# Another order for TensorE's last units of attention in a macaron block

## What was changed

Three places change. On GpSimd, sequence A's power for the attention norm comes before the clear of `q_rows` and no longer after it. On TensorE, the order of the last nine units is another: `weighted(GROUPS - 2, 1)` comes first, both halves of most units stand together, the transposes of `attn` and the projection of A are at other places, and the last `shifted` comes before `weighted(GROUPS - 1, 1)`. Near the end, A's last block of `ffn_out` comes before and no longer after the transposes of B's normalised rows. No operation is added or removed.

```diff
--- before.py
+++ after.py
@@ -340,8 +340,8 @@
             e.wait_ge(b2_halved, 1)
             add_row(A, b2_half[:, :], first)
             add_row(B, b2_half[:, :], first)
+            inverse_std(A, att)
             clear_rows(A, q_rows, slice(1, NG))
-            inverse_std(A, att)
             for g in range(NG, GROUPS - 1):
                 clear_rows(B, k_rows, slice(g, g + 1))
             inverse_std(B, att)
@@ -921,34 +921,37 @@
                 shifted(u, 0)
                 shifted(u, 1)
 
-            shifted_pair(UNITS - 9)
+            weighted(GROUPS - 2, 1)
+            shifted(UNITS - 9, 0)
+            shifted(UNITS - 9, 1)
             shifted(UNITS - 8, 0)
-            weighted(GROUPS - 2, 1)
+            shifted(UNITS - 8, 1)
             e.wait_ge(s_used, len(taken))
             e.wait_ge(m_low, LAST_PAIR + 1)
             e.transpose(s_pair[0][0:2 * PARTS * T, 1, 0:P], m_stage[:, LAST_PAIR % 2, :].bitcast(F32), ident[:, :])\
                 .then_inc(last_max_turned, 1)
-            shifted(UNITS - 8, 1)
+            turn_attn(A, s_pair[0][:, 0, :])
             shifted(UNITS - 7, 0)
-            turn_attn(A, s_pair[0][:, 0, :])
             shifted(UNITS - 7, 1)
+            weighted(GROUPS - 2, 2)
             shifted(UNITS - 6, 0)
-            weighted(GROUPS - 2, 2)
             shifted(UNITS - 6, 1)
+            weighted(GROUPS - 2, 3)
             shifted(UNITS - 5, 0)
-            weighted(GROUPS - 2, 3)
             shifted(UNITS - 5, 1)
+            shifted(UNITS - 4, 0)
             e.wait_ge(last_max_out, 1)
             project_out(A, s_pair[0][:, 1, :])
-            shifted_pair(UNITS - 4)
+            shifted(UNITS - 4, 1)
+            shifted(UNITS - 3, 0)
+            shifted(UNITS - 3, 1)
+            shifted(UNITS - 2, 0)
             turn_o(GROUPS - 2, s_pair[0][:, 0, :])
-            shifted_pair(UNITS - 3)
-            shifted(UNITS - 2, 0)
             weighted(GROUPS - 1, 0)
             shifted(UNITS - 2, 1)
             shifted(UNITS - 1, 0)
+            shifted(UNITS - 1, 1)
             weighted(GROUPS - 1, 1)
-            shifted(UNITS - 1, 1)
             weighted(GROUPS - 1, 2)
             turn(A, second, in_one(s_pair[0][:, 1, :]))
             weighted(GROUPS - 1, 3)
@@ -961,8 +964,8 @@
             project_out(B, st_bank[2])
             keep_warm(TAIL, shared[:, :])
             ffn_out(A, second, in_one(st_bank[0]), (0,), range(FT - 1))
+            ffn_out(A, second, in_one(st_bank[0]), (0,), range(FT - 1, FT))
             turn(B, second, in_one(st_bank[1]))
-            ffn_out(A, second, in_one(st_bank[0]), (0,), range(FT - 1, FT))
             hidden(B, second, second[A].h_ready)
             ffn_out(B, second, in_one(st_bank[2]), (0,))
 
```

## The computation

```python
x = L0_attn_x                                     # (16, 512, 128), f32
x = x + 0.5 * ffn(layernorm(x), W1, b1, W2, b2)   # W1, W2 made ternary; 128 -> 512 -> 128, exact gelu
x = x + attention(layernorm(x), wq, bq, ...)      # 16 heads of 8, softmax(q k^T / 4) v, out projection
x = x + 0.5 * ffn(layernorm(x), W1, b1, W2, b2)
```

## Baseline

| what | value |
|---|---|
| median of 3 runs | 149.64 us |
| the profiled execution | 149.54 us, span of its slowest core 147.8 us |
| TensorE matmul busy | 138.7 us, 94% |
| VectorE / ScalarE / GpSimd busy | 107.3 / 106.3 / 49.5 us |
| granted TensorE clock | 0.9 or more of full in every slice |
| chain that ended last | TensorE 79%, ScalarE 10%, VectorE 4% |
| ScalarE exponentials (L479) | 122, 599 ns each |
| TensorE `shifted` (L843) / `weighted` (L862) | 122, 453 ns each / 456, 417 ns each |

### One profiled run, no edit

The page is one execution under the profiler, slowest core; times in us unless marked ns, Lnnn a source line. Parts: engine busy times, 40 slices in busy tenths (PEclk is TensorE's granted clock), DMA queues, the critical chain, the costliest instruction groups (busy, mean ns, idle before and its releaser), DMA issues.

```text
span 147.8 us, 2995 instructions; the slowest of 8 cores (146.8 to 147.8 us)
## 1 busy us (share of the span) xinstructions
PE 138.7 (94%) x1056; PEld 76.8 (52%) x1056; DVE 107.3 (73%) x180; ACT 106.3 (72%) x208; POOL 49.5 (34%) x83
## 2 busy tenths in 40 slices
PE   4989999999999999999999999999999999799991
PEld 4979996555543334334334344334334352278790
DVE  0973538986999998998998998998996226436501
ACT  4169447699798897897897797897897778751250
POOL 7939991895873541241011011011011003202300
PEclk9999999999999999999999999999999999999999
DMA  5930000122232122231221210000000000000011
GB/s 145 223 114 0 4 11 4 36 52 57 78 89 75 52 57 63 75 89 41 69 77 38 72 44 2 7 0 2 2 0 7 2 0 2 0 4 2 0 71 71
DMA packets 4407, 6.41 MB, mean 43 GB/s; under 512 B 1096, under 2 KB 1704, under 8 KB 4392
## 3 DMA queue, kind: packets, MB, share of 16 engines
q1 hardware_dynamic: 4392, 6.22, 16.3%
HBM read 1.78 MB, written 0.52 MB: 16 GB/s over the span
## 4 chain that ended last, share of the span: by engine, by line
PE 79%; ACT 10%; DVE 4%; issue 3%; POOL 1%; ACTq 0%; DVEq 0%; POOLq 0%
PE shared L862 22%; PE st_bank L843 17%; PE s_pair L812 9%; PE st_bank L711 6%; PE shared L740 5%; ACT probs L479 4%; PE s_pair L872 3%; PE st_bank L717 3%; ACT o_sb L494 2%; PE shared L711 2%; PE s_pair L684 2%; PE st_bank L676 1%; PE s_pair L689 1%; DVE stats L522 1%; PE st_bank L832 1%
## 5 line engine op out<-in xcount | busy, mean ns | idle before, releaser
L619 DVE TENSOR_REDUCE row_max<-s_pair 128x2 f32<-128x1024 f32 x64 | 77.0, 1224 | 7.3 <-PE s_pair L812 6.0
L479 ACT ACTIVATE probs<-st_bank 128x512 f32<-128x512 f32 x122 | 66.0, 599 | 12.3 <-PE st_bank L843 8.5
L843 PE MATMUL st_bank<-q_rows,k_rows 64*128 64x512 f32 x122 | 45.2, 453 | 0.4 <-ACT probs L479 0.3
L812 PE MATMUL s_pair<-k_rows,q_rows 64*128 64x512 f32 x128 | 43.6, 453 | 0.2 <-DVE k_rows L565 0.2
L862 PE MATMUL shared<-probs,v_aug 128*32 128x256 f32 (+1 forms) x456 | 39.4, 417 | 0.1
L843 PEld LDWEIGHTS st_bank<-q_rows,k_rows 64*128 64x128 f32 x122 | 18.6, 184 | 24.2 <-ACT probs L479 14.2
L361 POOL CAST m_stage<-row_max 128x8 fp32r<-128x8 f32 x16 | 3.0, 189 | 58.8 <-DVE row_max L619 58.8
L812 PEld LDWEIGHTS s_pair<-k_rows,q_rows 64*128 64x128 f32 x128 | 17.3, 184 | 3.1 <-issue 1.3
L862 PEld LDWEIGHTS shared<-probs,v_aug 128*32 128x32 f32 x456 | 9.0, 107 | 18.0 <-ACT probs L479 11.6
L402 ACT ACTIVATE h<-s_pair,const 128x512 f32<-128x512 f32 x16 | 9.8, 690 | 6.3 <-PE s_pair L689 4.0
L300 POOL TENSOR_TENSOR rstd<-var_eps,minus_half 128x4 f32<-128x4 f32 x6 | 6.2, 1041 | 20.4 <-DVE var_eps L532 20.3
(11 more groups left out here) (120 smaller groups left out, 150.6 us busy)
## 6 DMA issues: line engine op xcount, KB each, us to landing
q_rows<-q_parts SPq DMA_DIRECT2D x28, 64.0 KB, 2.0
k_rows<-k_parts SPq DMA_DIRECT2D x28, 64.0 KB, 2.0
const<-in_consts SPq DMA_DIRECT2D x1, 640.0 KB, 7.4
res<-in_x SPq DMA_DIRECT2D x2, 256.0 KB, 2.9
h<-in_w SPq DMA_DIRECT2D x2, 256.0 KB, 5.2
out<-res SPq DMA_DIRECT2D x2, 256.0 KB, 2.1
q_rows<-m_turned SPq DMA_DIRECT2D x16, 8.0 KB
const<-in_consts SPq DMA_DIRECT2D x1, 72.0 KB, 5.2
```

The lines of the kernel that those rows point to most:

```text
L479: e.activation(probs[:, v % PROB_SLOTS, kt, s, :], ring_bank(n)[:, :], ACT.Exp, scale=SCALE)\
L619: e.tensor_reduce(row_max[:, v % 2, :, t], score_bank(n)[:, :, :], AX.X, ALU.max).then_inc(s_used, 1)
L812: i = e.matmul(score_bank(n)[:, s, :], q_rows[rows, g, hh, t * P:(t + 1) * P], k_rows[rows, g, hh, :], start=True, stop=True)
L843: e.matmul(ring_bank(n)[:, :], k_rows[rows, g, hh, kt * P:(kt + 1) * P], q_rows[rows, g, hh, :], start=True, stop=True).then_inc(bank_fill ...
```

## A guess before measuring

TensorE was taken to bound the kernel in the last nine units. Grouping (0.8 to 1.0 us), the swap (0.1 us) and the power (0.15 us) were put together at about 1.0 us, giving 148.65 us, range 148.1 to 149.25 us.

## Measured

New time over old: 0.9885, so faster.

The changed kernel takes 147.92 us (147.85 to 148.09, 4 runs) against 149.63 us (149.58 to 149.78) for the kernel before: a ratio of 0.9885, 95% interval 0.9868 to 0.9903. The profiled span of the slowest core went from 147.8 to 146.2 us, with the same 2995 instructions. TensorE's granted clock was 0.996 to 1.0 on every core before and 0.998 to 1.0 after, the 2.4 GHz level in both, so the clock is not part of the difference. One execution among the experiments, at 165.04 us, showed a granted clock of only 0.82 to 0.83 on the four cores of one die and is left out of its ratio.

What follows compares the result with a forecast made beforehand.

Steps and rivals of the forecast that it cites:

- Shifted matmuls grouped into fewer runs: Last nine units, TensorE: eighteen shifted matmuls in six runs instead of nine, about 4.4 to 3.6 us, 0.8 to 1.0 us gained.
- only shifted matmuls were taken to pay for grouping: Last nine units: what counts is how shifted matmuls are grouped; no saving was counted for grouping weighted sums or transposes.
- ScalarE keeps up with the new order: Last nine units: ScalarE follows TensorE's new order, with a wait of about 0.1 us in the run before o's transposes.
- a way to 150.0 us: Last units: ScalarE starts 1 us later and bounds, B's later transposes add 0.3 us; chance of slower 0.06.
- The swap of A's last output matmuls with B's transposes near the end: Near the end, TensorE: A's output matmuls fill the wait for B's normalised blocks, 0.1 us gained.
- GpSimd's power ahead of the clear: GpSimd: power starts at 18.24 instead of 18.86 us; only some 0.15 of the 0.6 us reaches the path.

## Afterwards

### Why the prediction was right in direction and too small

**The main cause.** TensorE ran the last nine units of attention without real gaps, and the same matmuls in another order took 13.80 us instead of 15.42 us. That 1.62 us is nearly all of the gain of 1.7 us. With the old order of these units put back and the rest of the change kept, the kernel took 149.77 us against 149.75 us for the kernel before. What the order saves is mostly changes of tile shape, the part of TensorE's array that one matmul uses: 64 rows by 128 columns for the shifted matmuls, 128 rows by 32 columns for the matmuls of a weighted sum, and the whole 128 by 128 for the transposes and projections (`64*128`, `128*32` and `128*128` in the trace). The same work takes 0.13 to 0.2 us longer when it stands behind work of another shape:

| work | behind another shape | behind the same shape |
|---|---|---|
| a whole weighted sum (8 matmuls of 512 columns) | 0.99 us | 0.86 us |
| four transposes of 128x128 | 0.59 us | 0.44 to 0.46 us |
| one or two shifted matmuls (64 rows, 512 columns) | 0.42 us | 0.23 us |

One boundary shows less: the eight projection matmuls of A took 1.09 us behind shifted ones and those of B 1.00 to 1.02 us behind matmuls of the whole array; why it is only 0.07 to 0.09 us there was not tested.

The change of shape goes together with a change of number type, as the shifted matmuls read fp32r and the sums and transposes f32, but the type is not the cause. A sum behind transposes, both f32, took 1.04 to 1.07 us against 0.86 us behind another sum, and four f32 transposes between fp32r matmuls of the same shape took 0.45 to 0.46 us. The trace also shows what stops at a change: within one run the weights of the third shifted matmul were loaded from 118.28 us, while the pair ahead of it (118.18 to 118.68 us) still ran, but the first weights of the sum behind the pair of 116.82 us were loaded only at 117.18 us, 0.07 us before that pair's end, though the exponentials that this sum reads were done before 114.61 us, when ScalarE began on the next unit's.

The Trainium skill's page "TensorEngine Tiling (Array Packing)", section "Tiling Modes", under "Key Properties", says that "Changing tiling mode (not just tile) drains the TensorE". The trace agrees as far as the table and the late weight loads go; whether the emptying or the late load costs the time, no run here separates. The same list on that page of the Trainium skill says that different tiles can run matmuls in parallel. The trace agrees: one shifted matmul took 0.42 us, and two neighbours on the two halves of the array also 0.42 us.

**The 1.62 us, in parts.** Shifted matmuls: 4.70 us before, 3.48 us after, 1.22 us less; in this is 0.33 us of the first run of three, which had a wait inside it. Weighted sums that touch another one: 0.13 us twice. Transposes of attn behind the transpose of the maxima: 0.15 us. The sum is 1.63 us. Three moves, each made alone in the kernel before, gave their parts in the traces: one sum moved forward shortened the stretch by 0.47 us (to 14.95 us), the transposes moved next to the other transpose by 0.33 us (to 15.09 us), and the last shifted matmul moved ahead of a sum by 0.34 us (to 15.08 us). The remaining 0.5 us comes from runs that only join when several moves are made; its parts weren't run singly.

**Shifted matmuls grouped into fewer runs, forecast at 0.8 to 1.0 us: right mechanism, a little small.** It measured 1.22 us. The count of runs (nine to six) was right, and each of the two orders was priced within about 0.1 us: 4.6 us with a wait of 0.2 us, and 3.6 us; measured 4.70 and 3.48 us. The run of three was priced with the gap of 0.08 us that followed it before, and that gap is gone.

**The step that failed: only shifted matmuls were taken to pay for grouping.** The prediction had no term for the weighted sums and the transposes, as if they kept their 0.99 and 0.59 us wherever they stood. But a change of shape costs at both ends of a run, also in the work that follows. The term left out is 0.26 us for sums and 0.15 us for transposes, 0.41 us in all; without it 147.92 us came out below the range. The forecast's own terms (0.8 to 1.0, 0.1 and 0.15 us) also add to 1.05 to 1.25 us and not to the 1.0 us that gave 148.65 us. As measured the terms are 1.22 us for shifted matmuls, 0.41 us for sums and transposes, none for the swap near the end and 0.14 us for the power: about 1.8 us, against 1.7 us in the times. The trace before already had the evidence: four transposes behind matmuls of the whole array took 0.46 us (at 130.37 us of its trace), behind shifted ones 0.59 us (at 115.81 us).

**ScalarE keeps up with the new order: right.** The forecast also named a way to 150.0 us, with ScalarE starting 1 us later and becoming the bound. It did stand idle 1.00 us near the start of the last nine units, but it still finished its last exponential 2 us before TensorE's last sum ended, and the 150.0 us did not come. There is little room, though: with the transposes of attn moved behind the next pair, the pair's second matmul waited 0.37 us for a bank, and the kernel took 148.53 us.

**The swap of A's last output matmuls with B's transposes near the end, forecast at 0.1 us: wrong, it is 0 by the traces.** B's hidden layer's matmuls start 0.21 us earlier relative to the last copy of `shared`, but behind 0.69 us of idle time the four of them take 1.19 us and not 0.99 us. From that copy to B's first gelu it is 11.81 us with the swap and 11.82 us without; the changed kernel without the swap took 148.11 us, 0.985 to 0.9905 of the time before, an interval that holds the changed kernel's 0.9885 but is too wide to tell 0.1 us from 0. The prediction counted when the matmuls may start and not what the first of them costs after a pause.

**GpSimd's power ahead of the clear, forecast at 0.15 us: right by the traces.** The four transposes of A's normalised rows took 0.44 us in all four kernels with the power first, and 0.56 to 0.61 us in all four with the clear first. From the first hidden layer's first matmul to the last nine units it was 102.23 to 102.31 us in the former and 102.39 to 102.43 us in the latter, so the gain is not lost on the way. A difference this small can't be seen in the timed runs.

### What to carry to other kernels

Where TensorE is the bound and interleaves work in different tile shapes, count the stretches of one shape, not the instructions: the work behind a boundary took 0.13 to 0.2 us less here once the boundary was gone, for shifted matmuls, weighted sums and transposes alike. Put short pieces of the same shape next to each other (a transpose next to a transpose, a sum next to a sum) and give halves of the array even partners, and check that the engine that empties the banks still has them free in time. An earlier start that is bought with an idle stretch of TensorE ahead of it can give the gain back in the first matmuls after the pause.

### What was not expected of the hardware

Two whole weighted sums in a row took 1.85 us and two apart 1.98 us, with no gap on the chain in either case. Four matmuls of 512 columns took 0.99 us right behind other matmuls of the whole array and 1.19 us behind an idle 0.69 us, at the same granted clock of 1.00; in the first feed-forward, behind an idle 0.66 us, they took 1.16 to 1.17 us. Three or four shifted matmuls both took 0.66 us, as one and two both took 0.42 us. And the same 256 KB weight loads took 5.2 us to land in one execution and 6.1 us in another, and the first hidden layer started anywhere between 10.12 and 10.76 us in the eight profiled ones, a spread of 0.64 us, which is more than most of the moves tested here are worth.
